# Attention block: the turns of the products and quotients move from TensorE to VectorE, small work to GpSimd

### What does this kernel compute?

```python
xn = _layernorm(x, axis=-1)
q, k, v = (proj(Wq), proj(Wk), proj(Wv))          # (x @ W.T) split into 16 heads of 16
q = q * cos + _rotate_half(q) * sin
k = k * cos + _rotate_half(k) * sin
att = jnp.einsum('bhqd,bhkd->bhqk', q, k) / math.sqrt(hd)
mask = jnp.triu(jnp.full((T, T), -jnp.inf, dtype=att.dtype), k=1)
att = jax.nn.softmax(att + mask, axis=-1)
out = jnp.einsum('bhqk,bhkd->bhqd', att, v)
out = out.transpose(0, 2, 1, 3).reshape(B, T, D)
out = out @ Wo.T
x = x + out + _L0_ffn_ref(xn, w_gating, w_linear)
```

### Which lines change?

The four transposes of the products, and the ScalarE copy ahead of them, are replaced by one VectorE transpose that turns each block of 32 by 32 of bank 6 by itself: a block holds 32 tokens of one head, so afterwards a partition is a token of a block and the 32 columns are the head's 16 values, the sum and the rest. The quotients of two steps fill the 32 columns of `divided`, and a second VectorE transpose turns these blocks back into the layout that the projection takes. The heads of a step are now every second head, so that two steps fit together. The product with the reciprocal, the low part of the quotients and the split of the maxima go from VectorE to GpSimd. The projection of a batch is issued one step later, and the last step works in two halves of the tokens, with two stores.

```diff
-        denom = [sb(f"denom{n}", [P, TT, HG]) for n in range(2)]
+        denom = [sb(f"denom{n}", [P, BLOCKS]) for n in range(2)]
...
-            attn = sb("attn", [P, C, TT, P], at=pb)
-            attn_t = [sb(f"attn_t_{part}", [P, C, TT, P], F32R, at=pb) for part in "hl"]
-            pv_sb = sb("pv_sb", [P, T], at=pb)
+            divided = sb("divided", [P, T], at=pb)
+            attn = sb("attn", [P, T], at=pb)
+            attn_t = [sb(f"attn_t_{part}", [P, C, T], F32R, at=pb) for part in "hl"]
+            pv_t = [sb(f"pv_t{n}", [P, T], at=pb) for n in range(2)]
...
-                if u == 0 and n > 0 and n % G == 0:
-                    pair_order.append(("turn", n // G - 1, 1))
-                if u in (2, 3) and n > 0 and n % G == 0:
+                if u in (2, 3) and n > G and n % G == 1:
                     pair_order.append(("y", n // G - 1, u - 2))
                 if u == 1 and n + 2 < STEPS:
                     pair_order.append(("max", n + 2, 0))
-                if u == 3 and n >= 0 and n % G == G - 1:
-                    pair_order.append(("turn", n // G, 0))
-        pair_order += [("y", B - 1, 0), ("turn", B - 1, 1)]
+        pair_order.append(("y", B - 1, 0))
         place = {key: at for at, key in enumerate(pair_order)}
...
-                c, h0 = g // 2, HG * (g % 2)
+                c = g // 2
                 for o in range(2):
-                    heads = slice(h0 + 2 * o, h0 + 2 * o + 2)
+                    heads = slice(HG * o + g % 2, HG * o + HG, 2)
...
+            for o in range(2):
+                t = slice(2 * o, 2 * o + 2)
+                sp.wait_ge(s_ye, o + 1)
+                sp.dma_start(out_t[B - 1, :, t], res[:, TT * (B - 1) + 2 * o:TT * (B - 1) + 2 * o + 2, :]).then_inc(s_out, 16)
+            sp.wait_ge(s_out, 16 * (B + 1))
...
+            def split_max(n):
+                for u in (NP - 2, NP - 1):
+                    pool.wait_ge(s_free[buffer("s1", n, u)], earlier("s1", n, u) + 1)
+                pool.wait_ge(s_pair, filled("max", n - 2, 0))
+                parts = m_parts[n % 2]
+                pool.tensor_copy(parts[:, 0], m_neg[n % 2][:]).then_inc(s_mh, 1)
+                pool.wait_ge(s_mh, n + 1)
+                pool.tensor_tensor(parts[:, 1], m_neg[n % 2][:], parts[:, 0].bitcast(F32),
+                                   ALU.subtract).then_inc(s_m, 1)
+            def normalise(n):
+                o = HD * (n % 2)
+                pool.wait_ge(s_den, n + 1)
+                pool.tensor_tensor(blocks(divided[:])[:, :, o:o + HD], blocks(pv_t[n % 2][:])[:, :, 0:HD],
+                                   denom[n % 2][:].unsqueeze(2).broadcast_to([P, BLOCKS, HD]),
+                                   ALU.mult).then_inc(s_norm, 1)
+            def attn_lo(i, c):
+                pool.wait_ge(s_ate, C * i + c + 1)
+                if c == 0 and i:
+                    pool.wait_ge(s_pair, filled("y", i - 1, 1))
+                pool.tensor_tensor(attn_t[1][:, c], attn[:], attn_t[0][:, c].bitcast(F32),
+                                   ALU.subtract).then_inc(s_atl, 1)
             pool.wait_ge(s_ve, TT * B)
-            load_v(0, 0)
-            select(0)
-            for n in range(1, STEPS):
-                if n >= 2:
-                    pool.wait_ge(s_pv, n - 1)
-                load_v(n // G, n % G)
-                select(n)
+            for n in range(-1, STEPS):
+                if n + 1 < STEPS:
+                    if n >= 1:
+                        pool.wait_ge(s_pv, n)
+                    load_v((n + 1) // G, (n + 1) % G)
+                    for tile, exps in TILE_EXPS[:3]:
+                        select(n + 1, tile, exps)
+                if n > 0 and n % 2 == 0:
+                    attn_lo((n - 2) // G, (n - 2) % G // 2)
+                if 0 <= n < STEPS - 1:
+                    normalise(n)
+                if n + 3 < STEPS:
+                    split_max(n + 3)
+                if n + 1 < STEPS:
+                    select(n + 1, *TILE_EXPS[3])
...
-            def turned_attn(i, c):
-                act.wait_ge(s_pair, filled("turn", i, c))
-                act.copy(attn_t[0][:, c], pair[buffer("turn", i, c)][:, 0, :].rearrange(
-                    "p (t q) -> p t q", t=TT)).then_inc(s_ate, 1)
-            def copy_pv(n):
-                act.wait_ge(s_pv, n + 1)
-                act.copy(pv_sb[:], bank[PV_BANK]).then_inc(s_pve, 1)
+            def attn_hi(i, c, tokens=slice(0, T)):
+                act.wait_ge(s_atn, C * i + c + 1 + (tokens.start > 0))
+                act.copy(attn_t[0][:, c, tokens], attn[:, tokens]).then_inc(s_ate, 1)
...
+                        attn_hi((n - 2) // G, (n - 2) % G // 2)
+            for o in range(2):
+                attn_hi(B - 1, C - 1, slice(o * D, o * D + D))
...
-            def normalise(n):
-                g = n % G
-                dve.wait_ge(s_ot, n + 1)
-                src = bank[PV_BANK].rearrange("p (t h e) -> p t h e", t=TT, h=HG)
-                dve.reciprocal(denom[n % 2][:], src[:, :, :, HD]).then_inc(s_den, 1)
-                dve.wait_ge(s_den, n + 1)
-                c, o = g // 2, 64 * (g % 2)
-                dve.tensor_tensor(attn[:, c, :, o:o + 64].rearrange("p t (h d) -> p t h d", h=HG),
-                                  src[:, :, :, 0:HD],
-                                  denom[n % 2][:].unsqueeze(3).broadcast_to([P, TT, HG, HD]),
-                                  ALU.mult).then_inc(s_norm, 1)
-            def turned_attn(i, c):
-                b = buffer("turn", i, c)
-                dve.wait_ge(s_ate, C * i + c + 1)
-                dve.tensor_tensor(attn_t[1][:, c], pair[b][:, 0, :].rearrange("p (t q) -> p t q", t=TT),
-                                  attn_t[0][:, c].bitcast(F32), ALU.subtract).then_inc(s_free[b], 1)
+            def turn_pv(n, tokens=slice(0, T)):
+                half = tokens.start > 0
+                dve.wait_ge(s_pv, n + 1)
+                if n >= 2:
+                    dve.wait_ge(s_norm, n - 1)
+                turned = pv_t[n % 2][:, tokens]
+                dve.transpose(turned, bank[PV_BANK][:, tokens]).then_inc(s_pvt, 1)
+                dve.wait_ge(s_pvt, n + 1 + half)
+                dve.reciprocal(denom[n % 2][:, tokens.start // SQ:tokens.stop // SQ],
+                               blocks(turned)[:, :, HD]).then_inc(s_den, 1)
+            def normalise(n, tokens):
+                o = HD * (n % 2)
+                bs = slice(tokens.start // SQ, tokens.stop // SQ)
+                dve.wait_ge(s_den, n + 1 + (tokens.start > 0))
+                dve.tensor_tensor(blocks(divided[:])[:, bs, o:o + HD], blocks(pv_t[n % 2][:])[:, bs, 0:HD],
+                                  denom[n % 2][:, bs].unsqueeze(2).broadcast_to([P, bs.stop - bs.start, HD]),
+                                  ALU.mult).then_inc(s_norm_end, 1)
+            def turn_back(i, c, tokens=slice(0, T)):
+                if last_chunk(i, c):
+                    dve.wait_ge(s_norm, STEPS - 1)
+                    dve.wait_ge(s_norm_end, 1 + (tokens.start > 0))
+                else:
+                    dve.wait_ge(s_norm, G * i + 2 * c + 2)
+                if C * i + c:
+                    dve.wait_ge(s_atl, C * i + c)
+                    dve.wait_ge(s_ate, C * i + c)
+                dve.transpose(attn[:, tokens], divided[:, tokens]).then_inc(s_atn, 1)
+            def attn_lo(i, c, tokens):
+                dve.wait_ge(s_ate, C * i + c + 1 + (tokens.start > 0))
+                dve.tensor_tensor(attn_t[1][:, c, tokens], attn[:, tokens],
+                                  attn_t[0][:, c, tokens].bitcast(F32), ALU.subtract).then_inc(s_atl_end, 1)
...
-                    if u == 0 and n > 0 and n % G == 0:
-                        turned_attn(n // G - 1, 1)
-                    if u in (2, 3) and n > 0 and n % G == 0:
+                    if u == 1 and n > 0 and n % 2 == 0:
+                        turn_back((n - 2) // G, (n - 2) % G // 2)
+                    if u in (2, 3) and n > G and n % G == 1:
                         add_attention(n // G - 1, u - 2)
-                    if u == 4 and n >= 0 and n % G == G - 1:
-                        turned_attn(n // G, 0)
-                    if u == 4 and n >= 0:
-                        normalise(n)
-                if n + 3 < STEPS:
-                    split_max(n + 3)
-            turned_attn(B - 1, 1)
+                    if u == 4 and 0 <= n < STEPS - 1:
+                        turn_pv(n)
+            halves = [slice(o * D, o * D + D) for o in range(2)]
+            for tokens in halves:
+                turn_pv(STEPS - 1, tokens)
+                normalise(STEPS - 1, tokens)
+                turn_back(B - 1, C - 1, tokens)
+            for tokens in halves:
+                attn_lo(B - 1, C - 1, tokens)
...
-                        pe.wait_ge(s_norm, n)
+                        pe.wait_ge(s_pvt, n)
...
-            def turn_pv(n):
-                pe.wait_ge(s_pve, n + 1)
-                for t in range(TT):
```

(101 more changed lines are left out.)

### What does the profiler show before the change?

One profiled execution on the slowest core, in us unless ns is written; L12 is line 12 of the kernel. 1 busy time (PEld: TensorE's weight loads), 2 busy tenths in 40 slices (PEclk: granted clock), 3 DMA queues, 4 the chain that ended last, 5 costly groups with the idle time before them and its releaser, 6 DMA issues. The chain is left out here.

```text
span 338.0 us, 5807 instructions
## 1 busy us (share of the span) xinstructions
PE 270.1 (80%) x2176; PEld 166.9 (49%) x2176; DVE 250.6 (74%) x400; ACT 188.9 (56%) x348; POOL 96.3 (28%) x135
## 2 busy tenths in 40 slices
PE   1456394997799599839699998899988999789973
PEld 1243272775586476425354554475544655455442
DVE  2999979799889957997767887668876688776022
ACT  3678347448448524510457776457765577656840
POOL 4654551133024111300023332123321233212420
PEclk9995879799699789975858999799997999999999
DMA  7930000255995335100033666525444244401001
GB/s 241 386 126 0 4 5 0 68 195 166 178 174 200 143 124 198 53 0 4 1 85 78 187 186 185 135 68 99 95 93 93 87 92 88 90 4 62 4 0 64
DMA packets 21379, 34.31 MB, mean 101 GB/s; under 512 B 1756, under 2 KB 8540, under 8 KB 21352
## 3 DMA queue, kind: packets, MB, share of 16 engines
q1 hardware_dynamic: 21352, 33.94, 36.7%
HBM read 18.94 MB, written 14.68 MB: 99 GB/s over the span
## 5 line engine op out<-in xcount | busy, mean ns | idle before, releaser
L558 ACT ACTIVATE probs<-pair_g 128x512 f32<-128x512 f32 (+2 forms) x128 | 64.6, 531 | 31.8 <-PE pair_g L1030 29.6
L429 POOL TENSOR_SCALAR_AFFINE_SELECT probs<-probs 128x512 f32<-128x512 f32 x64 | 40.6, 635 | 135.7 <-ACT probs L558 134.4
L675 DVE TENSOR_REDUCE m_neg<-pair_x 128x2 f32<-128x768 f32 (+3 forms) x53 | 57.1, 1078 | 18.4 <-PE pair_x L880 18.3
L1030 PE MATMUL pair_g<-q_st,k_st 50*128 50x512 f32 (+3 forms) x160 | 52.0, 390 | 12.9 <-DVE m_neg L675 6.6
L675 DVE TENSOR_REDUCE m_neg<-pair_y 128x2 f32<-128x1024 f32 (+3 forms) x40 | 39.8, 995 | 12.1 <-PE pair_y L880 11.8
L1061 PE MATMUL pair_u<-probs,v_st 128*32 128x128 f32 (+3 forms) x512 | 46.5, 462 | 0.6 <-DVE attn L786 0.5
L399 POOL TENSOR_TENSOR qk<-rot 128x512 f32<-128x512 f32 x16 | 23.6, 1472 | 80.2 <-DVE rot L651 80.2
L558 ACT ACTIVATE probs<-pair_u 128x512 f32<-128x512 f32 x64 | 33.2, 519 | 18.1 <-PE pair_u L1030 17.3
L893 PE MATMUL pair_x<-k_st,q_st 48*128 48x512 f32 (+3 forms) x138 | 38.6, 395 | 3.2 <-DVE m_neg L675 3.2
L1030 PEld LDWEIGHTS pair_g<-q_st,k_st 50*128 50x128 f32 x160 | 27.2, 196 | 26.6 <-DVE m_neg L675 7.8
L860 PE MATMUL pair_x<-w_qkv_h,xn_t_h 128*128 128x512 f32 x32 | 17.5, 547 | 17.0 <-DVE xn_t_l L597 11.8
(11 more groups left out here) (132 smaller groups left out, 610.6 us busy)
## 6 DMA issues: line engine op xcount, KB each, us to landing
q_scr<-hl SPq DMA_DIRECT2D x24, 256.0 KB
k_scr<-hl SPq DMA_DIRECT2D x24, 256.0 KB
q_st<-q_scr SPq DMA_DIRECT2D x32, 192.0 KB, 4.5
k_st<-k_scr SPq DMA_DIRECT2D x32, 192.0 KB, 5.0
res<-L_attn_x SPq DMA_DIRECT2D x4, 512.0 KB, 3.5
out<-res SPq DMA_DIRECT2D x4, 512.0 KB, 3.0
w_raw_gu<-L_ffn_w_gating SPq DMA_DIRECT2D x2, 512.0 KB, 5.3
w_raw_gu<-L_ffn_w_gating SPq DMA_DIRECT2D x1, 1024.0 KB, 8.2
```

Source lines behind the costliest of these rows:

```text
L429: pool.affine_select(diag, diag, [[0, HG], [1, P]], ALU.is_ge, 0.0, base=0, channel_multiplier=-1).then_inc(s_sel, 1)
L558: act.activation(probs[(n + 1) % 2][tile][:, 2 * o + p:2 * o + p + nh, :], bank[S2_BANK[v % 3]][:, 0:nh * w].rearrange("p (h q) -> p h q", ...
L675: dve.tensor_reduce(heads, scores, AX.X, ALU.max, negate=True).then_inc(s_free[b], 1)
L1030: done = pe.matmul(bank[S2_BANK[v % 3]][:, hh * w:(hh + 1) * w], k_st[g][part, p + hh, j * P:(j + 1) * P], q_st[g][part, p + hh, j * P:T], ...
```

### What were the times without the change?

| | before |
|---|---|
| time, median of 3 runs | 346.67 us (341.07 to 347.38) |
| the profiled execution, its time and span | 339.88 us, span 338.0 us |
| TensorE matmul (PE) busy | 270.1 us (80%) |
| TensorE weight load (PEld) busy | 166.9 us (49%) |
| VectorE (DVE) busy | 250.6 us (74%) |
| ScalarE (ACT) busy | 188.9 us (56%) |
| GpSimd (POOL) busy | 96.3 us (28%) |

### What did the forecast say?

The prediction took TensorE, busy 18.84 of 20 us, to set the pace of the 16 attention steps. 10 us gained there and 2 us at the end took 12 us off 346.67, giving 335 us, range 327 to 344.

### What happened to the run time?

Faster: a run takes 4.0% less time than it did.

The kernel after takes 327.32 us (median of 4 runs, 327.20 to 327.60), the kernel before 343.96 us over 4 runs (341.07 to 347.38). The ratio is 0.9596, 95% interval 0.9573 to 0.9619, so about 14 us of 341 are gone; it leaves out disturbed runs, as the 347 us ones of before are. The profiled spans are 325.8 us and 338.0 us.

A forecast was written before the change was run, and what follows sets the result against it.

The forecast's parts named there:

- TensorE sets the pace of the steps: In the 16 attention steps: TensorE was taken as the limit, busy 18.84 of 20 us, VectorE 14.96, GpSimd 5.77.
- Half of all that leaves TensorE is gained: In the attention steps: at most 22 us leave TensorE, about half returns as waits for VectorE, 10 us count as gained.
- A VectorE transpose costs about 0.684 us: On VectorE: each added transpose was priced like a 128x512 subtraction, 0.684 us, so 24 of them make 16.4 us.
- The rival, a transpose at twice the price: In the steps: 16.4 us more make VectorE the limit, ending at about 351 us; slower by over 2% had chance 0.07.
- VectorE's load hardly changes: On VectorE: 16.4 us of transposes come; subtractions of 5.5 us, products of 6.8 us and the maxima's splits go.
- The end gives 2 us: From the copy to the last addition: 7.9 us becomes an estimated 5.5 us in halves, so 2 us gained.

### Why was the prediction right in direction and where its steps failed?

The main cause of the gain is that TensorE no longer turns the quotients through the two buffers of the S1 scores at the batch ends: with their turn alone left out of the old kernel it took 331.9 us instead of 341.7, 9.8 us of the roughly 14 that the change brings. The prediction took 12 us off the 346.67 us known then, to 335 us, and its range of 327 to 344 us only just holds the 327.3 us measured. Taken off the 341 us against which the 14 are counted, its 12 us would give 329; its terms were these.

**TensorE sets the pace of the steps.** This was the step that failed. TensorE is busy 18.84 of 20 us, but a plain step, one away from the batch ends, is a ring of both engines: TensorE fills a score buffer, VectorE reduces it, and the next step's scores wait for that. A plain step takes 8.65 us before, 8.61 after, and 8.61 with the products' transposes left out of the old kernel altogether. Of the 0.66 us that the products' transposes took in a step, 0.61 came back as a wait for VectorE's maxima. The Trainium skill, page "Perfetto Trace Analysis", section "Identifying the Most-Contended Engine", says that the share of matmul busy time is not a good measure of how close TensorE is to its roofline, the most that it can do, as pipelined instructions look smaller in the trace. Here the share misled for another reason, the ring.

**Half of all that leaves TensorE is gained.** The prediction put the products' transposes (10.5 us), the quotients' transposes (6.4 us) and two waits into one sum of 22 us and counted 10 of it, as the rest would come back as waits for VectorE's maxima and its transpose. The total came close by luck, the parts did not. TensorE's wait for the maxima did rise, from 6.6 to 10.4 us, but ahead of the products, which wait for the transpose, it idled 0.1 us in all. The products' transposes were worth nothing that the runs show: leaving them out gave a ratio of 0.9994 (0.9940 to 1.0047), since TensorE made them while it would have waited. The quotients' turn was worth 9.8 us, more than its 6.4 us of transposes, since both engines also waited for the buffer that it held.

How the buffer and the transposes share this is only in part shown. With three of four quotient transposes left out and the buffer still held, the time did not fall (ratio 1.0077), though that run also had a lower clock at one batch end. With the transposes kept and no buffer held, 7.1 us were gained by the medians, but in the profiled executions the nine steps around the batch ends took 97.7 us before, 94.7 in that run and 89.5 without the turn. At the third batch end, where the granted clock was 1.00 in all three, its two steps took 23.4, 22.3 and 21.4 us: in these executions 1.1 us for the buffer and 0.9 for the transposes. At the first two batch ends of the kernel before another 1.1 to 1.4 us each went with a granted clock of 0.53 to 0.62. Why the clock fell at two of three ends with the same idling stays open, and so does the exact share of the buffer.

**A VectorE transpose costs about 0.684 us.** It measured 0.674 us from PSUM and 0.645 us from SBUF on average, halves included; a full one takes 0.70 to 0.72, a half one 0.41 to 0.45 us, so 256 columns more cost 0.25 to 0.28 us, 1.0 to 1.1 ns a column. The Trainium skill, page "Vector Engine (DVE) Microarchitecture Reference", section "The reshape front-end and per-opcode configuration", says that the transpose sustains one element per cycle per lane, and the page "VectorE: DVE Perf Modes", section "Specifications", gives the engine a clock of 0.96 GHz, by which a column would be 1.04 ns, an estimate. The trace agrees. The rival, a transpose at twice the price, did not come about.

**VectorE's load hardly changes.** It went from 250.6 to 249.8 us, and this term carried more than the prediction saw. With product, low part and split put back on VectorE, the kernel after takes 337.25 us, 9.9 us more: the transposes cost a plain step nothing only because that work left VectorE, on which the ring of such a step turns.

**The end gives 2 us.** From the end of the last products to the end of the span it was 11.3 us and is 8.5, so 2.8. Against it, the last products took 4.0 us instead of 2.4 in the profiled execution, at a granted clock of 0.50.

The projection, issued a step later, is a smaller part that no run isolates: with the quotients' turn left out and the projection at its old place, the three steps around the first and second batch end take 30.2 us each, in the kernel after 29.2.

### What carries over to other kernels?

An engine that is busy 94% of a stretch need not set its pace: look at what its busy time ends against. Where two engines hand buffers to each other, time taken off one of them can come back as a wait, while a third user of the same buffers can cost more than its own work, because it holds a place until the slowest reader behind it is done. Before work is moved onto an engine in such a ring, see how much slack it has at that point of the step, and move other work off it first.

### What did the runs show of the hardware?

Less work on TensorE did not mean less time. With three of four quotient transposes left out of the old kernel the granted clock was 0.81 from 286 to 300 us, around its third batch end, where the kernel before had 1.00 in that stretch, and the time rose by 0.8%. TensorE idled 0.81 us there instead of 0.48 ahead of the fifth unit; that this brought the clock down is not shown, as the old kernel idled alike at its three batch ends and the clock fell at the first two alone. In the kernel after, the clock stood at 0.50 (1.2 GHz of 2.4) from 314 to 316 us, within the 32 products of the last step, which took 4.0 us instead of 2.4; shortly before, TensorE had idled 0.28 and 0.57 us for ScalarE's exponents.

GpSimd's price depends on the shape. Its 128x512 subtraction took 1.28 us where VectorE took 0.68, its 128x256 product 0.62 against 0.42, and the two operations on 16 columns 0.20 and 0.22 against 0.18 each when put back on VectorE (0.28 and 0.19 on average in the kernel before). In this kernel that costs little: GpSimd is busy about 8 of 20 us, and VectorE waited for its product once, 1.2 us.
